# Second attention's following stage in pieces between its steps, PSUM banks 2 + 3 instead of 3 + 3, and the first layer's shared and routed experts in one block

**Profiler page.** The page is one execution under the profiler, slowest core; times in us unless marked ns, Lnnn a source line. Parts: engine busy times, 40 slices in busy tenths (PEclk is TensorE's granted clock), DMA queues, the critical chain, the costliest instruction groups (busy, mean ns, idle before and its releaser), DMA issues. The chain is left out here.

```text
span 2039.3 us, 30951 instructions
## 1 busy us (share of the span) xinstructions
PE 1686.1 (83%) x7445; PEld 1014.7 (50%) x7446; DVE 1028.4 (50%) x2629; ACT 723.5 (35%) x1537; POOL 592.6 (29%) x703
## 2 busy tenths in 40 slices
PE   7996669767774867999999965534999999999998
PEld 4665536445552431333333334422666666666665
DVE  3555949823334767888888724532222222222222
ACT  2221135224442442777777731100222222222222
POOL 0001135257771101211221213442222333223322
PEclk9997579855556996999999976656999999999999
DMA  3004110056665997555666339960112221122111
GB/s 129 31 21 196 62 39 0 1 142 161 161 138 155 302 297 159 140 140 139 146 147 146 99 105 85 118 49 11 31 29 31 31 31 29 29 31 31 30 31 27
DMA packets 172467, 187.73 MB, mean 92 GB/s; under 512 B 32898, under 2 KB 146979, under 8 KB 171395
## 3 DMA queue, kind: packets, MB, share of 16 engines
q1 hardware_dynamic: 142946, 147.88, 30.0%
q0 software_dynamic: 28480, 38.89, 11.3%
q10 hardware_dynamic: 992, 0.40, 0.1%
HBM read 117.62 MB, written 67.86 MB: 91 GB/s over the span
## 5 line engine op out<-in xcount | busy, mean ns | idle before, releaser
L2302 PE MATMUL d_ps<-W,d_xT 128*128 x1136 | 368.7, 468 | 1.2 <-ACT d_xT L2354 1.2
L1683 DVE TENSOR_REDUCE t_nm<-t_ps 128x1 f32<-128x512 f32 x512 | 317.6, 683 | 56.0 <-PE t_ps L1564 55.9
L2393 DVE SCALAR_TENSOR_TENSOR d_a<-d_th,d_ps 128x352 f32<-128x352 f32 x142 | 74.1, 522 | 462.1 <-ACT d_th L2363 358.6
L1641 ACT ACTIVATE t_pr<-t_ps 128x512 f32<-128x512 f32 x512 | 265.0, 604 | 72.2 <-PE t_ps L1574 71.5
L2302 PEld LDWEIGHTS d_ps<-W,d_xT 128*128 128x128 f32 x1136 | 205.7, 191 | 116.0 <-issue 26.4
L1564 PE MATMUL t_ps<-t_ks,t_qs 96*128 96x512 bf16 x512 | 202.2, 398 | 25.3 <-DMA t_ks<-qk 20.3
L2341 PE MATMUL d_ps<-W,d_bT 128*128 (+1 forms) x852 | 213.8, 393 | 2.1 <-issue 0.8
L1574 PE MATMUL t_ps<-t_qs,t_ks 108*128 108x512 bf16 x512 | 193.0, 382 | 3.4 <-ACT t_pr L1641 2.9
L2256 POOL DMA_INDIRECT d_xg<-rows,d_idx x71 | 69.5, 979 | 415.7 <-DMA d_idx<-slots 354.6
L2341 PEld LDWEIGHTS d_ps<-W,d_bT 128*128 128x128 f32 (+1 forms) x852 | 150.2, 189 | 48.0 <-issue 31.7
L1583 PE MATMUL t_ps<-t_pr,t_va 128*32 128x512 f32 x1024 | 136.4, 605 | 0.1
(11 more groups left out here) (250 smaller groups left out, 2575.3 us busy)
## 6 DMA issues: line engine op xcount, KB each, us to landing
e_w<-in_w SPq DMA_DIRECT2D x128, 128.0 KB, 2.7
qk<-p_part SPq DMA_DIRECT2D x96, 128.0 KB, 3.1
acc<-b_zero SPq DMA_DIRECT2D x8, 1024.0 KB, 10.6
p_acc<-acc SPq DMA_DIRECT2D x16, 512.0 KB, 5.8
v_heads<-p_v SPq DMA_DIRECT2D x8, 1024.0 KB, 5.3
t_va<-v_heads SPq DMA_DIRECT2D x32, 256.0 KB, 5.0
t_qs<-qk SPq DMA_DIRECT2D x32, 192.0 KB, 3.2
t_ks<-qk SPq DMA_DIRECT2D x32, 192.0 KB, 3.8
```

The lines of the kernel that those rows point to most:

```text
L1641: act.activation(pr[:, x % NPR, :], ps[:, NBANK + x % NBANK, :], ACT.Exp, scale=float(HD) ** -0.5)\
L1683: dve.tensor_reduce(nm[u][:, x:x + 1], ps[:, x % NBANK, :], AX.X, ALU.max, negate=True)\
L2302: last = pe.matmul(ps[:, HB + 2 * half + w, 0:HH], xT[u][:, d, :], m.W[:, bass.ds(off + ((w * DT + d) * H2 + half * HH), HH)], start=(d == ...
L2393: dve.scalar_tensor_tensor(a[:, half, :], th[:, half, :], 1.0, ps[:, HB + 2 * half, 0:HH], ALU.add, ALU.mult)\
```

**Old kernel.**

| what | value |
|---|---|
| median of 3 runs | 2037.5 us |
| profiled execution | 2040.98 us, span 2039.3 us, mean granted clock 0.859 |
| DVE's last instruction of `route_0` starts | 270.94 us |
| `shared_0`, first matmul, and first instruction of `experts_0` on DVE | 279.82 us, 413.08 us |
| last matmul of `experts_0`, first of `project_1` | 613.23 us, 639.05 us |
| `attention_1`, first matmul and last group of matmuls | 775.01 us, 1188.63 us |
| `finish_1`, first matmul | 1201.28 us |
| `experts_1`, first matmul | 1405.86 us |

**Reference program.**

```python
x = x + tanh(g_xattn[0]) * attention_0(layernorm(x), ctx)           # one head, causal
x = x + tanh(g_ffn[0])   * moe_0(layernorm(x))     # 64 experts of 128, top 6, 96 tokens each, and a shared expert of 512 (gelu)
x = x + tanh(g_xattn[1]) * attention_1(layernorm(x), ctx)           # 16 heads of 16, softmax, then @ Wo.T
x = x + tanh(g_ffn[1])   * moe_1(layernorm(x))     # 8 experts of 704, top 2, silu gate
```

**Patch.**

`finish_1` and its DRAM copy of the attention are gone. Its work for a batch is cut into 17 pieces that TensorE, ScalarE and DVE run inside later blocks of `attention_1`, one piece to a block, all through one PSUM bank `E`; to have that bank, the maxima use 2 banks instead of 3. Q and K of the attention lie in the space of the last two experts' weights, which are loaded behind the attention. `shared_0` and `experts_0` become `moe_0`: 5 chunks of the shared expert run ahead of the routed experts, the other 3 in pieces behind every second expert; gelu is one ScalarE function instead of a polynomial and tanh over three engines; DVE finds tokens from the start of the block; index columns are used in place.

```diff
-def shared_0(nc, m):
...
+def moe_0(nc, m):
+    NB = 8
+    AHEAD = 4
+    EARLY = 5
+    EVERY = 2
...
+            for n in range(EARLY):                     # TensorE
+                if n + 1 < EARLY:
+                    for f in range(FT):
+                        hidden(n + 1, f)
                 for t in range(CT):
+                    second(n, t)
+            pe.wait_ge(found, 4 * ROUNDS)
...
+            for e in range(E0):
+                if e + 2 < E0:
+                    rows(e + 2)
+                if e + 1 < E0:
+                    first_layer(e + 1)
+                second_layer(e)
+                if late_piece(e):
+                    n, piece = late_piece(e)
+                    if piece < FT:
+                        hidden(n, piece)
+                    else:
+                        second(n, piece - FT)
...
+            def gelu(e):                               # ScalarE
+                act.wait_ge(f_done, e + 1)
+                at_least(act, y_done, e - 1)
+                act.activation(ge[e % 2][:, :], ps[:, MB, 0:CAP], ACT.Gelu_apprx_tanh).then_inc(g_done, 1)
...
+            for r in range(ROUNDS):                    # DVE
+                find(m.keyT[:, :], eight[r % 2][:, :], 2 * r)
+                dve.tensor_copy(cand[:, r * R8:(r + 1) * R8], eight[r % 2][:, :]).then_inc(kept, 1)
+                if r % 3 == 2:
+                    add_shared(r // 3)
+            dve.wait_ge(moved, 32)
+            for r in range(ROUNDS):
+                find(both[:, :], first[:, r * R8:(r + 1) * R8], 2 * ROUNDS + 2 * r)
+            slots()
...
 def attention_1(nc, m):
-    NBANK = 3
+    NBANK, NPB = 2, 3
+    W_LATE = 2
...
+        def turn(banks, g, x):
+            return (STEPS * g + x) % banks
+        def before(banks, g, x):
+            return 0 if g == 0 and x < STEPS * NB % banks else x - banks + 1
+        def piece(s, n, done):
+            for back in (2, 1):
+                q = s + NB * CT * (back - 1) - 3 * CT
+                if q >= 0 and done[back]:
+                    yield q, n - back
...
                 x = HG * b + j                         # TensorE, maxima
-                at_least(pe, max_done, STEPS * k + (0 if x < NBANK else x - NBANK + 1))
-                pe.matmul(ps[:, x % NBANK, :], qs[g][0:KS, j, b * P:(b + 1) * P], ks[g][0:KS, j, :],
+                at_least(pe, max_done, STEPS * k + before(NBANK, g, x))
+                pe.matmul(ps[:, turn(NBANK, g, x), :], qs[g][0:KS, j, b * P:(b + 1) * P], ks[g][0:KS, j, :],
                           start=True, stop=True).then_inc(s_done, 1)
...
+                    back, ob = lagged(b, LAG_O)        # TensorE, one block
+                    if live[back]:
+                        times_v(k - back, n + (w - back) // NB, (w - back) % NB, ob)
...
+                    for q, batch in piece(CT * w + b, n, done):
+                        if q in (0, 1):
+                            att_turned(batch, q)
+                        elif q in (2, 3):
+                            projected(batch, q - 2)
+                        elif q in (7, 8):
+                            h_turned(batch, q - 7)
+                        elif q == 9:
+                            logits(batch)
+                        elif q == 14:
+                            places(batch)
...
+                for b in range(CT):                    # DVE
+                    for j in range(HG):
+                        if live[0]:
+                            maximum(k, w, b, j)
+                        if j == 1:
+                            for q, batch in piece(CT * w + b, n, done):
+                                if q == 3:
+                                    added(batch, 0)
+                                elif q == 4:
+                                    added(batch, 1)
+                                    statistics(batch, 0)
+                                elif q == 5:
+                                    statistics(batch, 1)
+                                    variances(batch)
+                                elif q in (6, 7):
+                                    normalised(batch, q - 6)
...
+                                elif q == 16:
+                                    slotted(batch)
...
+            def att_turned(b, h):
+                if h == 0:
+                    pe.wait_ge(att_done, NB * (b + 1))
+                    at_least(pe, pos_used, 2 * b)
+                else:
+                    pe.wait_ge(aT_out, 2 * b + 1)
+                for d in range(DT):
+                    for j in range(HT):
+                        last = pe.transpose(ps[:, E, (HT * d + j) * P:(HT * d + j + 1) * P],
+                                            att[:, HT * h + j, d * P:(d + 1) * P], m.ident[:, :])
+                last.then_inc(aT_done, 1)
...
+                if isinstance(k, int) and k == GROUPS + 2:     # SyncE
+                    sp.wait_ge(z_done, STEPS * GROUPS)
+                    for e in range(E1 - W_LATE, E1):
+                        for p in range(4):
+                            weights(e, p)
...
-                shared_0(nc, m)
-                experts_0(nc, m)
+                moe_0(nc, m)
...
-        finish_1(nc, m)
```

More of the change, by code:

```diff
@@ L694, in sem @@
             return counter(nc, m, ctx, name)
[L696 to L703, removed]
+        sw1 = sb("s_w1", [P, DT, SF])
+        sw2 = sb("s_w2", [P, FT, D])
         g = [sb(f"s_g{u}", [P, FT, S]) for u in range(2)]
@@ L748, in _ @@
             sp.dma_start(both[:, CAP:2 * CAP], cand[E0:2 * E0, :]).then_inc(moved, 16)
+            for e in range(NB, E0):
+                weights(e)
         @block.gpsimd
@@ L753, in _, with gather @@
                       allow_small_or_imprecise_dtypes=True).then_inc(slotp_made, 1)
-            with pool.Fori(0, B) as n:
-                for f in range(FT):
-                    pool.wait_ge(sq_done, FT * n + f + 1)
+            def gather(e):
+                u = e % NB
+                if e >= NB:
+                    pool.wait_ge(y_out, e - NB + 1)
                     apart(m, pool)
[L758 to L764, removed]
+                pool.indirect_dma_start(xg[u][:, :], None, m.rows[:, :],
+                                        bass.IndirectOffsetOnAxis(ap=m.slots0[:, e:e + 1], axis=0)).then_inc(x_in[u], 16)
@@ new lines, in scatter @@
+            def scatter(e):
+                u = e % NB
+                pool.wait_ge(y_out, e + 1)
+                if e >= 2:
+                    pool.wait_ge(added[(e - 2) % NB], 16 * ((e - 2) // NB + 1))
+                apart(m, pool)
+                pool.indirect_dma_start(m.acc[e % 2], bass.IndirectOffsetOnAxis(ap=m.slots0[:, e:e + 1], axis=0),
+                                        y[u][:, :], None, compute_op=ALU.add).then_inc(added[u], 16)
+            pool.wait_ge(tok_step, 4)
+            apart(m, pool)
@@ L766, in _ @@
+            for e in range(AHEAD):
+                gather(e)
+            for e in range(E0):
+                if e + AHEAD < E0:
+                    gather(e + AHEAD)
+                scatter(e)
+            for u in range(NB):
+                pool.wait_ge(added[u], 16 * (E0 // NB))
         @block.tensor
         def _(pe):
-            pe.wait_ge(w_in, 32)
-            def hidden(n):
-                for f in range(FT):
[L773 to L787, removed]
-                for t in range(CT):
[L790 to L794, removed]
@@ L796, in _, with hidden, second @@
-            hidden(0)
-            chunks(pe, body)
+            def hidden(n, f):
+                at_least(pe, sg_done, FT * n + f - 1)
+                for d in range(DT):
+                    last = pe.matmul(ps[:, HB + f % 2, :], sw1[:, d, f * P:(f + 1) * P], m.hT_all[:, d, n * S:(n + 1) * S],
+                                     start=(d == 0), stop=(d == DT - 1))
+                last.then_inc(sh_done, 1)
+            def second(n, t):
+                pe.wait_ge(sg_done, FT * (n + 1))
+                if n:
+                    pe.wait_ge(x_done, CT * (n - 1) + t // 2 * 2 + 2)
+                for f in range(FT):
+                    last = pe.matmul(ps[:, SB + t // 2, (t % 2) * D:(t % 2 + 1) * D], g[n % 2][:, f, t * P:(t + 1) * P], sw2[:, f, :],
+                                     start=(f == 0), stop=(f == FT - 1))
+                last.then_inc(sy_done, 1)
@@ new lines, in rows, with first_layer @@
+            def rows(e):
+                u, v = e % NB, e % 2
+                pe.wait_ge(x_in[u], 16 * (e // NB + 1))
+                at_least(pe, xT_out, e - 1)
+                for d in range(DT):
+                    last = pe.transpose(ps[:, XB + v, d * P:d * P + CAP], xg[u][:, d * P:(d + 1) * P], m.ident[0:CAP, 0:CAP])
+                last.then_inc(xT_done, 1)
+            def first_layer(e):
+                u, v = e % NB, e % 2
+                pe.wait_ge(w_in[u], 32 * (e // NB + 1))
+                pe.wait_ge(xT_out, e + 1)
+                at_least(pe, g_done, e)
```

(264 more changed lines are left out.)

872 lines of the change are left out of this document (274 added, 598 removed).

**Outcome.** The edit saved 2.5% of the run time.

The kernel took 1982.76 us (median of 4 runs, 1975.6 to 1996.94) against 2035.71 us for the kernel before (median of 4): the ratio is 0.9748, 95% interval 0.9712 to 0.9783. The profiled execution took 1975.6 us, its span is 1973.8 us, and the mean granted clock rose from 0.859 to 0.913.

A forecast was written before the change was run, and what follows sets the result against it. It took TensorE's program order to bound the second attention and GpSimd to pace the first layer's experts; 180 - 150 - 40 = -10 us. It predicted 2022 us, range 1960 to 2085 us.

The forecast's parts named there:

- the sum of -10 us: Whole kernel: attention 180 us longer, 150 us back from the separate stage, 40 us gained in the first layer.
- TensorE's program order sets the block: Second attention: TensorE's order bounds it, busy 361 of 364 us, with a block of 2.85 us.
- the fourth maxima matmul waits for the second reduction instead of the first: Second attention, two maxima banks: one reduction later, 0.6 us in each of 128 blocks, about 77 us.
- TensorE's pieces add in full: Second attention: TensorE's pieces of the following stage come behind V, adding an estimated 8 us a batch.
- DVE's long pieces overrun the room: Second attention: of DVE's about 16 us a batch, statistics, choice and gates overrun a block's room by perhaps 8 us.
- not by 180: Second attention: total growth of some 180 us, from about 77 us for the bank and about 105 us for the pieces.
- The 150 us that were to come back: Behind the second attention: the separate 212.7 us stage goes, about 65 us stay, about 150 us come back.
- The other way out: Second attention: waits lower TensorE's clock or DVE pieces delay every block; growth 240 us, kernel about 2085 us.
- The start of the first layer's experts: First layer: the experts start some 45 us earlier; 40 us were counted as gain.
- the search from the start: First layer: DVE searches from about 272 us, so the second search ends near 365 us instead of 404 us.
- the late shared pieces may hold the experts up a little: First layer's experts' stage, paced by GpSimd: late shared pieces may delay it slightly; 40 us counted after some 45 us earlier.
- a loss of 30 us net: Second layer: attention growth of some 180 us against about 150 us back from the separate stage.

**Why the prediction was right in its direction, and wrong in its parts.**

The forecast was a small gain, 2022 us (the sum of -10 us alone gives 2027.5); measured were 1982.76 us, 53 us below the kernel before and 39 us below the forecast, inside the range of 1960 to 2085 us. The main cause of the measured outcome is the first layer: with the fused shared and routed experts alone, and the second layer untouched, the kernel took 1987.5 us (0.9763 of before), while the second layer's pieces and banks alone took 2035.6 us (0.9997). The two parts, -50.3 and -2.2 us, add up to the whole. The large restructuring of the attention paid for itself and no more.

In the second attention a block is four pairs of score matmuls and then V, the matmuls by V that end it; a batch has 16 blocks.

- That TensorE's program order sets the block, and that with two maxima banks the fourth maxima matmul waits for the second reduction instead of the first, held. With two banks and nothing else changed, V started 2.30 us behind the block's first matmul instead of 1.85 us. The size was off: the prediction added a whole reduction, 0.6 us, to each block, 77 us in all; the attention grew by 52 us. Before, the fourth matmul had room: it started 1.32 us behind the block's first, and the first reduction had ended 1.11 us behind it. With two banks the second reduction ends 1.66 us and the matmul starts 1.77 us behind, so only 0.45 us of the 0.62 us are paid.
- That TensorE's pieces add in full, about 8 us a batch, held. With each projection computed twice, the block grew by 1.72 us for 1.73 us of matmuls. In the first batch of the trace after, the blocks with a piece on TensorE are 7.8 us longer, all together, than with two banks and no pieces.
- That DVE's long pieces overrun the room that a block leaves by about 8 us a batch failed, and it is the largest miss. In the same batch the blocks without a piece on TensorE grew by 1.8 us in all, 0.25 to 0.73 us in four of them and nothing in the other four. The pieces were put at 16 us a batch: in 497 us of the attention after, DVE was busy 366.2 us, of which reductions and divisions are 324.1 us; the remaining 42 us over 6.5 batches are 6.5 us a batch. There was room as well: normalising twice (0.64 us more of DVE in each of two blocks) cost nothing in one block and 0.44 us in the other.
- Not foreseen: TensorE waits for the maxima that GpSimd spreads by DMA, 13.6 us after (last section) against 0.5 us before.
- So the attention grew by 138 us and not by 180: 52 us for the bank, some 67 us for seven batches of pieces at 9.6 us (an estimate from that first batch), 14 us for the spread maxima, and a few us more. The 150 us that were to come back from the separate stage were met: 220.2 us from the last V to the last experts became 69.5.
- The other way out, that waits lower TensorE's clock or DVE delays every block and the attention grows by 240 us, did not come about: TensorE was busy 463 of 497 us and the granted clock was 0.98 there against 1.00 before.
- The start of the first layer's experts, some 45 us earlier, was met, 372.0 us instead of 417.8. The reason given, the search from the start, holds only in part. The last step of the lists of tokens began 35.6 us earlier (at 367.9 instead of 403.5 us), and another 9.6 us came from the step to the first gather, where the kernel before still computed a shared chunk until 411.8 us. The prediction also left out that the early search needs three shared chunks out of TensorE's way. With all eight shared chunks ahead of the experts TensorE was busy with them until 392 us, the experts started at 411.4 us, and one execution took 2032.2 us. In that kernel the search waited for the chunks, so it does not tell how much the early search is worth alone; by an estimate the experts could have started at 397 us at the earliest. No run separates the single gelu function, which also took work from DVE.
- That the late shared pieces may hold the experts up a little, for which 5 us were taken off, failed. The experts' stage, from its first transposes to the projections' first, is 221.3 us before and 217.2 us after, with 24 more pieces in it.

So the gain came from the part that the prediction had nearly right, 40 us forecast and 51.8 us in the trace. The attention's part was forecast as a loss of 30 us net and came out at -13 us in the trace, -2 us by the runs. The bank's price, the length and the effect of the DVE pieces and the late pieces' price were all taken too high, on the same side, and a range of 125 us held the time all the same.

**What to carry to other kernels.**

Work that a stage's limiting engine does not do may go into that stage for nothing: three shared chunks, 30 us of TensorE ahead of the experts, went into an experts' stage that GpSimd's DMAs pace, and the stage did not get longer (217.2 us, 221.3 before). TensorE's pieces in a stage that TensorE's order already bounds cost their full length. Before a PSUM bank is taken from a rotation, read from the timeline which wait its loss lengthens, take off the room that this wait still has, and multiply by the blocks: here 0.45 us in a block, 52 us over 128 blocks, a third of what the removed stage gave back. Price a change of two parts by each part alone.

**What the runs showed of the hardware.**

The granted clock of TensorE was 0.92 in the first 101 us of the experts' stage after, where the shared pieces stand between the experts' matmuls, and 0.54 in the same stage with all shared chunks ahead; before, it was 0.50 over the stage, which is the lower of the two levels, 1.2 GHz of 2.4. In the kernel after the last shared piece ended at 515 us, and from 530 to 545 us the granted clock was 0.50 again. The stage was 191 us long from 372 to 563 us, and TensorE's extra work was done without lengthening it. GpSimd was busy 146.6 us of these 191, and for another 36.9 us, some 0.3 us ahead of most of its DMAs, it waited for nothing that the profile shows; before, it was busy 148.8 of 199 us. So the stage follows GpSimd, and not TensorE. The Trainium skill's page "TensorE: Matmul & The Clock Gate", Part 1, calls the throttled state the default, which activity releases; the traces agree in direction, 0.92 with the added work and 0.54 without.

The lists' scatters and the spreading of the maxima are both DMAs that GpSimd issues. The timelines of GpSimd and TensorE after, around the longest wait, and TensorE's waits from 745 to 1330 us (us in total, times, longest):

```profile
903.32 0.96 POOL L1619 DMA_INDIRECT slots<-f_src,f_dst  x1 [0.30 <-issue]
906.30 1.05 POOL L1625 TENSOR_TENSOR f_rstd<-f_ve,minus_half 128x4 f32<-128x4 f32 x1 [2.02 <-DVE f_ve L1907]
908.14 0.68 POOL L1584 DMA_DIRECT2D W<-t_mT  x1 [0.79 <-ACT t_mT L1785]
```

```profile
914.50 0.38 PE L1646 MATMUL t_ps<-W 96*128 96x512 bf16 x1
919.85 0.60 PE L1656 MATMUL t_ps<-W 108*128 108x512 bf16 x1 [4.97 <-DMA W<-t_mT]
```

```profile
PE t_ps L1656 <- DMA W<-t_mT: 13.6, 6, 5.0
...
PEld t_ps L1656 <- DMA W<-t_mT: 4.9, 2, 3.2
```

The spread was issued at 908.1 us, 4 us behind the last of three scatters, and TensorE got it at 919.9 us. The two kinds of rows must not be added: the weight loads' 4.9 us (PEld) lie in two of the matmuls' six waits, so TensorE lost 13.6 us. With two banks and no scatters inside the attention, no such wait stands in the trace; with the second layer's part of the change alone it is 16.4 us. That the scatters hold the spread up is therefore likely and not shown: the weights' and Q and K loads run at the same time, and no run took the scatters alone away. The Trainium skill's page "DMA: Bandwidth & Descriptors", section "SWDGE vs HWDGE vs iDMA", lists one queue for DMAs that GpSimd issues; no run here tells whether that is the reason.
